# Whole token rows in the experts' slots, plain tile loads, and a plain fp32 second product

## The edit

- Routing's scatter takes the whole normalized row: 256 channels, then the token's number, both weights and the number of its first expert, 260 words (1,040 bytes). Each row goes to two slots. The store to `tokens` goes, and so does that tensor. The row buffers become four in place of two, the slot buffers four in place of three.
- Before, one store at the start filled the whole table with pad entries. Now each expert's region has 256 rows more, and after the counts are known SyncE stores 256 pad rows behind the last row of each expert; tiles beyond the last one read a spare region.
- In the experts' stage SyncE loads a tile's 256 rows, and there are no gathers. VectorE forms each row's weight from the two weights and the first expert's number.
- The second product is 8 plain fp32 matmuls for a tile in place of 24 of the rounded parts. ScalarE writes gelu's result to SBUF, and the splitting of the hidden layer and of w2 goes.

```diff
-TABLE_ROWS = EXPERTS * NODES_PAD + 16 * TILE
+EXPERT_ROWS = NODES_PAD + TILE
+SPARE_AT = EXPERTS * EXPERT_ROWS
+TABLE_ROWS = SPARE_AT + TILE
+W_ID, W_FIRST, W_SECOND, W_EXPERT = C, C + 1, C + 2, C + 3
+ROW_WORDS = C + 4
...
 # plan_tiles
-            sp.wait_ge(s_mask, 2)
-            sp.dma_start(d["table"].rearrange("(p b) w -> p b w", p=P), t["pad_slots"]).then_inc(t["pads_stored"], 16)
...
 # route_tokens, SyncE
-                sp.wait_ge(s_token, (g + 1) * G)
-                sp.dma_start(token_view[:, g * G:(g + 1) * G, :], tokens[:, g % 2, :, :]
-                             ).then_inc(s_token_stored[g % 2], 16)
...
+            def pad(first):
+                sp.dma_start(d["table"][bass.ds(first, TILE), :].rearrange("(h p) w -> p h w", p=P), pad_rows[:]
+                             ).then_inc(s_pads, 16)
+
+            sp.wait_ge(s_pad_id, 1)
+            pad(SPARE_AT)
+            sp.wait_ge(s_pad_at, 1)
+            for e in range(E):
+                pad(sp.value_load(pad_at[0:1, e:e + 1], min_val=e * EXPERT_ROWS, max_val=e * EXPERT_ROWS + NODES_PAD))
...
 # route_tokens, ScalarE
-                if g >= 2:
-                    act.wait_ge(s_token_stored[g % 2], 16 * (g // 2))
+                b = g % SLOT_BUFS
+                if g >= SLOT_BUFS:
+                    act.wait_ge(s_scatter[b], 16 * 2 * G * (g // SLOT_BUFS))
                 for j in range(G):
-                    act.activation(tokens[:, g % 2, j, :], x1[:, g % 2, j, :], ACT.Identity,
+                    act.activation(tokens[:, b, j, 0:C], x1[:, g % 2, j, :], ACT.Identity,
...
-            for e in range(E):
-                act.wait_ge(weights[e], 32)
-                a, b = e * EXPERT_WORDS, (e + 1) * EXPERT_WORDS
-                act.activation(t["ffn_w2_high"][:, a:b], t["ffn_w2"][:, a:b], ACT.Copy).then_inc(s_kept, 1)
...
 # route_tokens, GpSimd
                     pool.indirect_dma_start(d["table"], bass.IndirectOffsetOnAxis(ap=slot[:, b, c, j:j + 1], axis=0),
-                                            entry[:, b, c, j, :], None).then_inc(s_scatter[b], 16)
+                                            tokens[:, b, j, :], None).then_inc(s_scatter[b], 16)
...
 # route_tokens, VectorE, ahead of the tile list
-            for e in range(E):
-                dve.wait_ge(s_high, e + 1)
-                a, b = e * EXPERT_WORDS, (e + 1) * EXPERT_WORDS
-                full = t["ffn_w2"][:, a:b]
-                dve.wait_ge(s_kept, e + 1)
-                dve.tensor_tensor(full.bitcast(F32R), full, high_again[:, e % 2, :], ALU.subtract).then_inc(s_low, 1)
...
 # run_experts
-                sp.dma_start(table[:, k, :, :], d["table"][bass.ds(first, TILE), :].rearrange("(h p) w -> p h w", p=P)
+                sp.dma_start(rows[:, k, :, :], d["table"][bass.ds(first, TILE), :].rearrange("(h p) w -> p h w", p=P)
...
-                for h in range(H):
-                    pool.indirect_dma_start(rows[:, row_slot, h, :], None, d["tokens"],
-                                            bass.IndirectOffsetOnAxis(ap=table[:, k, h, 0:1], axis=0)
-                                            ).then_inc(s_rows[row_slot], 16)
...
-                parts = ((hT_high, w2_high), (hT_high, w2_low), (hT_low, w2_high))
                 for h in range(H):
                     for hg in range(HG):
-                        for n, (rows_part, w_part) in enumerate(parts):
-                            last = pe.matmul(ps_2[:, q, h, :], rows_part[:, q, hg, h * P:(h + 1) * P],
-                                             w_part[:, bass.ds(e * (HG * C) + hg * C, C)],
-                                             start=(hg == 0 and n == 0), stop=(hg == HG - 1 and n == 2))
+                        last = pe.matmul(ps_2[:, q, h, :], hT[:, q, hg, h * P:(h + 1) * P],
+                                         w2[:, bass.ds(e * (HG * C) + hg * C, C)],
+                                         start=(hg == 0), stop=(hg == HG - 1))
...
-                    act.activation(ps_1[:, q, hg, :], ps_1[:, q, hg, :], ACT.Gelu,
+                    act.activation(hT[:, q, hg, :], ps_1[:, q, hg, :], ACT.Gelu,
...
-                    dve.tensor_copy(hT_high[:, q, a:b, :], ps_1[:, q, a:b, :]).then_inc(s_hT_high, 1)
...
+                for part, op, word in ((as_first, ALU.is_equal, W_FIRST), (as_second, ALU.not_equal, W_SECOND)):
+                    dve.scalar_tensor_tensor(part[:, q, :], rows[:, k, :, W_EXPERT], t["expert_f"][:, bass.ds(s, 1)],
+                                             rows[:, k, :, word], op, ALU.mult).then_inc(s_parts, 1)
```

More of the change, by code:

```diff
@@ L17 @@
 F32 = mybir.dt.float32
-F32R = mybir.dt.float32r
 BF16 = mybir.dt.bfloat16
@@ L89 @@
 assert EXPERT_WORDS == HG * C
-W1_AT, W2_HIGH_AT, W2_AT = 0, WEIGHT_WORDS, 2 * WEIGHT_WORDS
+W1_AT, W2_AT = 0, 2 * WEIGHT_WORDS
 assert W2_AT + WEIGHT_WORDS <= CG * (NODES_PAD + P) and WEIGHT_WORDS <= NODES_PAD < W2_AT
@@ L119, in phase @@
     nc.all_engine_barrier()
-PAD_WORDS = TABLE_ROWS // P * 2
-PADS_HELD = (NODES_PAD - PAD_WORDS) // (GROUP * P)
 assert STEP_CHUNKS * STEP_CHUNKS * P // 2 <= NODES_PAD + P
@@ L187, in _ @@
                 pads = slice(NODES_PAD + h * P, NODES_PAD + (h + 1) * P)
-                sp.dma_start(d["tokens"][pads, :], t["zeros"][:]).then_inc(t["pads_stored"], 16)
                 sp.dma_start(d["out"][pads, :], t["zeros"][:]).then_inc(t["pads_stored"], 16)
@@ L200, in _ @@
                       channel_multiplier=Z_COLS // TURN).then_inc(s_iota, 1)
-            pool.iota(t["pad_slots"][:, :, 0], [[1, TABLE_ROWS // P]], base=0,
-                      channel_multiplier=TABLE_ROWS // P).then_inc(s_iota, 1)
-            pool.memset(t["pad_slots"][:, :, 1], 0).then_inc(s_iota, 1)
             pool.iota(t["iota_i"][:], [[1, P]], base=0, channel_multiplier=0).then_inc(s_iota, 1)
@@ L234, in _ @@
             link(dve.tensor_copy(first_dst[:], g_dst[:, :, 0]))
-            dve.wait_ge(s_iota, 4)
+            dve.wait_ge(s_iota, 2)
             link(dve.tensor_scalar(due[:], due_i[:], float((Z_CHUNKS - 1) * Z_COLS), None, ALU.min))
@@ L241, in _ @@
             dve.tensor_copy(t["iota"][:], t["iota_i"][:]).then_inc(s_mask, 1)
-            dve.tensor_scalar(t["pad_slots"][:, :, 0], t["pad_slots"][:, :, 0], TILE - 1, NODES_PAD,
-                              ALU.bitwise_and, ALU.bitwise_or).then_inc(s_mask, 1)
             dve.wait_ge(s_wide, 1)
@@ L568, in _ @@
             zero_sums(NODE_TILES, 1)
+            pool.wait_ge(t["pads_stored"], 16 * (TILE // P))
             for g in range(GROUPS):
@@ L573, in _ @@
                                    ALU.pow).then_inc(s_rstd, 1)
-                if g == PADS_HELD:
-                    pool.wait_ge(t["pads_stored"], 16 + 32 * (TILE // P))
                 zero_sums(g * G, G)
@@ L1290, in route_tokens @@
         x1 = sb("x1", [P, 2, G, C], F32)
-        tokens = sb("tokens", [P, 2, G, C], F32)
+        tokens = sb("tokens", [P, SLOT_BUFS, G, ROW_WORDS], F32)
+        pad_rows = sb("pad_rows", [P, TILE // P, ROW_WORDS], F32)
+        pad_at = sb("pad_at", [P, E], I32)
         turned = sb("turned", [P, 2, C], F32)
@@ L1321, in route_tokens @@
         token_i = sb("token_i", [P, G], I32)
-        entry = sb("entry", [P, SLOT_BUFS, 2, G, 2], I32)
         L = FFN_LIST
@@ L1332, in route_tokens @@
         entered = sb("entered", [P, L], F32)
-        expert = sb("expert", [P, L], F32)
+        expert = t["expert_f"]
         first = sb("first", [P, L], F32)
@@ L1358, in route_tokens @@
         s_token = sem("s_token")
-        s_token_stored = [sem("s_token_stored0"), sem("s_token_stored1")]
+        s_pad_rows = sem("s_pad_rows")
+        s_pad_id = sem("s_pad_id")
+        s_pad_at = sem("s_pad_at")
+        s_pads = sem("s_pads")
         s_back = sem("s_back")
@@ L1372, in route_tokens @@
         s_b1T = sem("s_b1T")
[L1373 to L1377, removed]
         biases, *weights = t["ffn_loaded"]
@@ L1380, in route_tokens @@
         out_view = d["out"].rearrange("(n p) c -> p n c", p=P)
-        token_view = d["tokens"].rearrange("(n p) c -> p n c", p=P)
         block = ctx.enter_context(nc.Block())
@@ L1412, in _ @@
                     load(g + 2)
-                sp.wait_ge(s_token, (g + 1) * G)
-                sp.dma_start(token_view[:, g * G:(g + 1) * G, :], tokens[:, g % 2, :, :]
-                             ).then_inc(s_token_stored[g % 2], 16)
             for u in range(2):
                 sp.wait_ge(s_x1_stored[u], 16 * (N // 2))
-                sp.wait_ge(s_token_stored[u], 16 * (N // 2))
+            def pad(first):
[6 more added lines that the diff above has]
+                pad(sp.value_load(pad_at[0:1, e:e + 1], min_val=e * EXPERT_ROWS, max_val=e * EXPERT_ROWS + NODES_PAD))
+            sp.wait_ge(s_pads, 16 * (E + 1))
             sp.wait_ge(biases, 32)
+            for e in range(E):
+                sp.wait_ge(weights[e], 32)
         @block.scalar
@@ L1478, in _ @@
             ratio_of(N - 1)
-            act.wait_ge(s_x1, N * BANKS)
```

(124 more changed lines are left out.)

## What the kernel has to compute

```python
x = x + gnn(layernorm(x), edge_index, edge_weight, ...)
xt = layernorm(x)
# the experts, on xt
xn = (xt - mu) * rsqrt(var + EPS) * gamma + beta
logits = xn @ Wr + br
top_vals, top_idx = top_k(logits, 2)
w_full = softmax(top_vals) placed at top_idx
for e in range(8):
    h = gelu(xn @ W1[e] + b1[e])        # 256 -> 512
    y = y + (h @ W2[e] + b2[e]) * w_full[..., e, None]
x = x + y
```

## Where the time went without the edit

| what | before |
|---|---|
| median of three runs | 7,348.17 us |
| the profiled execution: its own time / its span | 7,332.57 us / 7,330.9 us |
| busy over the span: TensorE / VectorE / ScalarE / GpSimd | 3,516.1 / 3,080.4 / 833.4 / 3,713.6 us |
| granted TensorE clock, mean of the span, share of full speed | 0.689 |
| first and last turning of rows in the experts' stage, start | 6,597.5 / 7,304.0 us |
| bytes moved by DMA over the span | 559.26 MB |

### One profiled run, no edit

One profiled execution on the slowest core, in us unless ns is written; L12 is line 12 of the kernel. 1 busy time (PEld: TensorE's weight loads), 2 busy tenths in 40 slices (PEclk: granted clock), 3 DMA queues, 4 the chain that ended last, 5 costly groups with the idle time before them and its releaser, 6 DMA issues. The chain is left out here.

```text
span 7330.9 us, 125636 instructions
## 1 busy us (share of the span) xinstructions
PE 3516.1 (48%) x20036; PEld 3251.1 (44%) x20037; DVE 3080.4 (42%) x9295; ACT 833.4 (11%) x1874; POOL 3713.6 (51%) x3766
## 2 busy tenths in 40 slices
PE   7343444444344444354444443344444443539999
PEld 5343343333333333353333333333334342539998
DVE  6333333333333333453333333333333335655665
ACT  4000000000000000130000000000000003434444
POOL 3544444454444444354444444444444442557777
PEclk9666666666666666676666666666666665559999
DMA  6222222222222222132222222222222222634444
GB/s 174 73 71 72 69 69 72 70 72 70 70 70 71 71 70 69 56 100 72 71 69 70 70 72 71 70 70 70 72 69 69 69 70 63 151 87 75 78 78 76
DMA packets 371981, 559.26 MB, mean 76 GB/s; under 512 B 137057, under 2 KB 266753, under 8 KB 371778
## 3 DMA queue, kind: packets, MB, share of 16 engines
q0 software_dynamic: 190848, 449.23, 23.1%
q1 hardware_dynamic: 141090, 87.80, 4.9%
q10 hardware_dynamic: 39968, 21.44, 1.1%
HBM read 477.60 MB, written 80.47 MB: 76 GB/s over the span
## 5 line engine op out<-in xcount | busy, mean ns | idle before, releaser
L858 POOL DMA_INDIRECT c_messages<-h,c_indices x2996 | 2833.6, 946 | 2994.0 <-DVE c_indices L938 2140.3
L905 PE MATMUL c_partial<-c_onehot,c_messages 128*128 128x128 f32 x12504 | 2254.9, 349 | 3450.5 <-issue 1971.4
L905 PEld LDWEIGHTS c_partial<-c_onehot,c_messages 128*128 128x128 f32 x12504 | 2081.4, 256 | 3620.2 <-issue 2123.1
L956 DVE TENSOR_TENSOR sums<-sums,c_partial 128x256 f32 x3126 | 1317.6, 421 | 3694.1 <-remote 1858.8
L923 DVE TENSOR_SCALAR c_onehot<-iota,edge_dst,edge_w 128x128 f32<-128x128 f32 x3136 | 1114.0, 356 | 0.1
L844 ACT ACTIVATE sums<-c_z,columns 128x192 f32 x256 | 93.6, 416 | 5741.5 <-issue 5741.5
L1884 POOL DMA_INDIRECT out<-ffn_result,ffn_table x210 | 335.6, 1598 | 93.6 <-issue 58.9
L1925 PE MATMUL ffn_ps<-ffn_xT,ffn_w_tile 128*128 128x256 f32 x1680 | 381.9, 381 | 0.0
L1925 PEld LDWEIGHTS ffn_ps<-ffn_xT,ffn_w_tile 128*128 128x128 f32 x1680 | 312.5, 191 | 38.5
L1568 POOL DMA_INDIRECT table<-rt_entry,rt_slot x196 | 187.8, 958 | 180.6 <-DVE rt_slot L1716 124.7
L1867 POOL DMA_INDIRECT ffn_rows<-tokens,ffn_table x218 | 235.2, 1079 | 67.9 <-issue 64.3
(11 more groups left out here) (189 smaller groups left out, 2505.6 us busy)
## 6 DMA issues: line engine op xcount, KB each, us to landing
c_messages<-h ACTq DMA_DIRECT2D x8320, 1.0 KB
c_messages<-h SPq DMA_DIRECT2D x8320, 1.0 KB
c_messages<-h,c_indices POOLq DMA_INDIRECT x2996
x<-in_x SPq DMA_DIRECT2D x28, 896.0 KB, 6.5
h<-pi_h ACTq DMA_DIRECT2D x14, 896.0 KB
out<-rt_x SPq DMA_DIRECT2D x14, 896.0 KB
tokens<-rt_tokens SPq DMA_DIRECT2D x14, 896.0 KB
h<-ph_h SPq DMA_DIRECT2D x24, 512.0 KB
```

The costliest lines, as they stand in the source:

```text
L858: pool.indirect_dma_start(messages[:, k, :], None, source, bass.IndirectOffsetOnAxis(ap=indices[:, k:k + 1], axis=0)).then_inc(s_message[k ...
L905: last = pe.matmul(partial[:, k % TURN_BANKS, g * P:(g + 1) * P], messages[:, slot, g * P:(g + 1) * P], onehot[:, k % TURN_ONEHOTS, :], st ...
L956: dve.tensor_tensor(where, where, partial[:, k % TURN_BANKS, 0:C].rearrange("p (g n) -> p g n", g=CG), ALU.add).then_inc(s_added, 1)
```

## On the chip

The edit cost 0.64% of the run time.

The changed kernel took 7,397.58 us (median of 8 runs, 7,386.08 to 7,407.56) against 7,350.32 us for the kernel before on the same chips (median of 8, 7,342.79 to 7,361.56): a ratio of 1.0064, 95% interval 1.0053 to 1.0075. It is 47 us slower. The profiled execution has a span of 7,398.7 us, and GpSimd's busy time fell from 3,713.6 to 3,468.2 us and VectorE's from 3,080.4 to 2,820.9 us. Less work on two engines, and a longer kernel.

A forecast was written before the change was run, and what follows sets the result against it. The prediction took TensorE to set the pace of the experts' stage: 62 us more in the tiles less 10 given back made 52 us slower, 7,400 us, shaded to 7,396, range 7,370 to 7,415.

The forecast's parts named there:

- The price of the second product: Experts' stage, TensorE: 16 fp32 passes at 0.216 us instead of 24 at 0.120, 0.59 us more a tile, 62 us for 105 tiles.
- Freeing GpSimd and VectorE gives nothing in the tiles: Experts' stage: TensorE is busy 300 of 300 us, GpSimd 239 and VectorE 183, so relieving those two by itself gains nothing.
- 4 us from the 13 us of work on w2 at routing's end: Routing's end: VectorE's 13 us on w2 goes, but the tile list then runs beside slowing scatters, so 4 us gained.
- 3 us from the first tile: Start of the experts' stage: the first tile comes without a gather after its table, 3 us gained.
- 3 us from the last scatters: End of the experts' stage: the last scatters have no gathers between them, 3 us gained.
- Nothing in routing's groups: Routing: scatters carry 1,040 bytes a row in place of 8, but the store of whole tokens goes; counted as nothing.
- The way in which the kernel would not have been slower: Routing's 14 groups shorten some 2.5 us each without the token store, 35 us, ending at 7,362; faster 0.04, within 0.3% 0.15.

## Looking back

### Why the prediction was right

Forecast were 7,396 us, 48 us more than before; measured were 7,397.6 against 7,350.3 us, 47 more. The main cause of the outcome is the second product on TensorE, which was full before the change and after it (300 of 300 us, granted clock 1.00). For each tile it went from 24 passes of the split kind in 2.87 us to 16 fp32 passes in 3.45 us. With the fp32 product alone put into the kernel before, the time rose from 7,337.1 to 7,396.9 us and the stretch of the tiles (from the first second product to the last one's last weight load) from 701.9 to 763.3 us, the very length that it has in the changed kernel. With the split put back into the changed kernel the time was 7,331.7 us.

- **The price of the second product** was forecast by giving it the first product's passes: same shape, same type, 0.216 us each, so 0.59 us a tile and 62 us over 105 tiles. Measured: 0.58 us and 61.4 us. Counting passes alone (24 to 16) would have forecast a gain. The rows here show two recorded passes for an fp32 matmul, 0.43 us together, against 0.120 us for one of the split kind: 3.6 times, so three rounded passes (0.36 us) are cheaper than one fp32 matmul. The Trainium skill, "FP8 and Floating Point Precision", section "TensorE Precision Notes", says that true fp32 takes four passes through the array. In time the trace comes near that, if a rounded pass counts as one pass through the array, which no run here shows.
- **Freeing GpSimd and VectorE gives nothing in the tiles**: right but for some 6 us. With rows in the slots and no gathers, but the split product kept, the kernel gained 5 us (ratio 0.9986, 0.9975 to 0.9997), though GpSimd's busy time fell from 239 to 138 us in 300; the stretch of the tiles went from 701.9 to 696.1 us, TensorE full in both. With the fp32 product the stretch is 763.3 us whether the gathers are there or not.
- **4 us from the 13 us of work on w2 at routing's end**: about right for that part alone. From VectorE's copy of the experts' counts, with which the tile list begins, to the next stage's first VectorE operation it was 40.3 us before and 37.2 with the fp32 product alone; 43.5 with rows and split, and 40.0 in the changed kernel. So the work on w2 is worth 3.1 to 3.5 us of its 13, and the rows' part takes some 3 us back, with more steps in the list; the net of both is 0.3 us. The reason given, that the list then runs beside the last scatters, which slow it, is borne out: with the last 14 scatters held back until the list was done, the list took 21.9 us in place of 37.6. It is not the whole reason. With the fp32 product alone the list ended 4.8 us sooner, but GpSimd came to the next stage only 13.25 us behind its last scatter, 3.9 us after the list's end, where in the kernel before it was 2.1 us; that wait the prediction did not have.
- **3 us from the first tile**: too small. From the stage's first VectorE operation to the first second product it was 20.5 us and is 13.2 us, so 7.3 us. The part that was priced, the wait for the first tile's rows, gave 3.9 us (6.7 to 2.8 us until the first turning). Left out were the second tile's rows, which also come ahead of the first product (1.1 us), and TensorE's wait for the split hidden layer (1.0 us). Another 0.9 us is the first tile's first product, 5.55 us before and 4.61 after, in which the granted clock rose from 0.50 to 1.00 (1.2 to 2.4 GHz); with one profile each its cause is open.
- **3 us from the last scatters**: wrong. Behind the last pass the kernel needs 19.0 us, where it was 17.7. The gathers between the last scatters were not what held them. The timelines of the two kernels show that the pause between the last two tiles' scatters is nearly the same with gathers in it and without; first the kernel before:

```profile
7315.65 1.57 POOL L1884 DMA_INDIRECT out<-ffn_result,ffn_table  x1 [0.30 <-issue]
7317.52 1.01 POOL L1867 DMA_INDIRECT ffn_rows<-tokens,ffn_table  x1 [0.30 <-issue]
7318.84 0.98 POOL L1867 DMA_INDIRECT ffn_rows<-tokens,ffn_table  x1 [0.30 <-issue]
7320.46 1.62 POOL L1884 DMA_INDIRECT out<-ffn_result,ffn_table  x1 [0.64 <-issue]
```

Then the kernel after:

```profile
7381.49 1.55 POOL L1857 DMA_INDIRECT out<-ffn_result,ffn_rows  x1 [0.30 <-issue]
7386.11 1.55 POOL L1857 DMA_INDIRECT out<-ffn_result,ffn_rows  x1 [3.06 <-SPq L1838]
7387.96 1.55 POOL L1857 DMA_INDIRECT out<-ffn_result,ffn_rows  x1 [0.30 <-issue]
```

After the change the last tile's scatters wait 3.06 us for SyncE, which passes them on only when the tile before has landed; before, the two gathers lay in a pause of 3.24 us. What became longer lies behind the last scatter: 9.2 us to the end of the span, where it was 6.9. It is 9.3 us with the rows and the split product, and 6.7 with the fp32 product alone, so it goes with the rows; no run shows by what.

- **Nothing in routing's groups** was counted; from routing's first batch norm to the copy of the counts it took 339.0 us, 5.7 less than before. The kernels with one or both parts of the change lie at 339 to 343 us against 344.7, one profile each, and no experiment gives a cause. The way in which the kernel would not have been slower, 2.5 us from each of these 14 groups or 35 us, did not come about: it was 0.4 us a group.

So the large term was right in its mechanism and its size, and that the small ones came out at -12 us, where -10 was forecast, is luck: list (-0.3 for -4), first tile (-7.3 for -3), last scatters (+1.3 for -3) and groups (-5.7 for 0) are each off by 4 to 6 us and nearly cancel. The sum itself was 7,400 us; for shading it to 7,396 no reason was given, and that this came within 2 us of the median is luck too.

### What to carry to other kernels

Price a change of precision by the passes' measured rate in the same kernel, not by their number: here 16 fp32 passes cost more than 24 rounded ones. Where one engine fills every microsecond of a stage, taking work off its neighbours is worth what it gives at the stage's two ends, here some microseconds. And before booking work that is removed from a chain, look at what sets the pace of the steps behind it, and at which engine would then come last to the next stage.

### What the runs showed of the hardware

- The dependent VectorE steps of the tile list keep their own 0.28 us beside GpSimd's scatters but start up to 1.4 us apart in place of 0.31 us, and that goes on for some 2 to 4 us behind the end of the last scatter's instruction; holding back 14 of the scatters shortened the list by 15.7 us. The Trainium skill, "SBUF — State Buffer", section "Who interferes with whom", names VectorE instructions with two SBUF inputs, beside a GpSimd instruction that reads SBUF, and the two-port modes as those that contend with GpSimd. Here steps with one tensor input (TENSOR_SCALAR, 1.24 us idle before it) wait as those with two do (1.12 us); in which mode they ran the trace doesn't show, nor whether a port is what they wait for.
- A scatter of 128 rows costs GpSimd 0.96 us whether a row has 8 bytes or 1,040 (mean 958 and 960 ns over 196).
- Behind its last scatter GpSimd took 12.8 us to the next stage's first operation with the last scatters held back, and 13.25 us with the fp32 product alone, where in both nothing else was late; in the first the DMA view shows the queues idle within 2 us of that scatter. In the changed kernel such a wait would end only about 1 us ahead of the start that the list allows, so a shorter list could have given little more. What the wait consists of is open.
- The split product's 24 passes took 2.87 us with GpSimd's gathers beside them and 2.81 us without, 0.06 us a tile or 6 us in all; the plain fp32 product took 3.45 us either way. The cause wasn't tried.
